# Graph layer with residual and normalisation: biases loaded as broadcasts and written into the banks by ScalarE, first x in halves

**Trace summary.** How to read it: one execution, slowest core, us unless ns; L and a number is a source line. 1 busy time by engine, 2 the same in 40 slices (tenths; PEclk the granted TensorE clock), 3 DMA queues, 4 the chain that set the end, 5 groups by cost and what they waited for, 6 DMA issues and landing times.

```text
span 59.9 us, 1306 instructions
## 1 busy us (share of the span) xinstructions
PE 49.4 (82%) x399; PEld 47.1 (79%) x399; DVE 46.6 (78%) x112; ACT 47.9 (80%) x97; POOL 35.8 (60%) x72
## 2 busy tenths in 40 slices
PE   3998999999999999999999999999999995101000
PEld 3476979999999999999999999999999976000000
DVE  0048267299999989996999999899989999996200
ACT  0835279999999999988999999998999969896000
POOL 6200000000029999899989998998999869667000
PEclk9999999999999999999999999999999999999555
DMA  0659899999999999989999998066014502636980
GB/s 0 168 149 303 240 311 298 291 290 290 290 291 291 295 296 274 277 228 314 273 316 325 349 328 260 28 175 175 5 57 132 171 0 81 180 95 171 281 241 0
DMA packets 25662, 12.79 MB, mean 214 GB/s; under 512 B 820, under 2 KB 25656, under 8 KB 25656
## 3 DMA queue, kind: packets, MB, share of 16 engines
q1 hardware_dynamic: 24712, 12.26, 76.1%
q10 hardware_dynamic: 944, 0.46, 2.7%
HBM read 8.52 MB, written 4.19 MB: 212 GB/s over the span
## 4 chain that ended last, share of the span: by engine, by line
PE 69%; DVE 18%; POOL 2%; issue 2%; ACT 1%; DVEq 0%; ACTq 0%; POOLq 0%
PE hg_ps L356 22%; PE sum_ps L371 18%; PE hg_ps L361 11%; PE xT_ps L350 10%; DVE stats L572 5%; DVE rows L566 4%; PE hg_ps L331 3%; DVE vals L561 3%; PE hg_ps L340 2%; POOL rstd L287 2%; DVE var_eps L578 1%; ACT gate L481 1%; DVE rows L586 1%; DVE xT_lo L554 1%; PE sum_ps L379 1%
## 5 line engine op out<-in xcount | busy, mean ns | idle before, releaser
L287 POOL TENSOR_TENSOR rstd<-var_eps,minus_half 128x8 f32<-128x8 f32 (+1 forms) x9 | 13.6, 1511 | 16.8 <-DVE var_eps L578 16.7
L297 POOL TENSOR_SCALAR rows<-rows,rstd,shift 128x128 f32<-128x128 f32 x44 | 19.0, 449 | 0.7
L371 PE MATMUL sum_ps<-vals,mask 128*128 128x128 f32 x128 | 17.0, 275 | 0.7 <-DVE vals L561 0.7
L356 PE MATMUL hg_ps<-wcat_hi,xT_hi 128*128 128x256 f32 x64 | 17.1, 301 | 0.0
L371 PEld LDWEIGHTS sum_ps<-vals,mask 128*128 128x128 f32 x128 | 15.6, 192 | 0.9 <-issue 0.9
L356 PE MATMUL hg_ps<-wcat_lo,xT_hi 128*128 128x256 f32 x64 | 15.8, 281 | 0.0
L473 ACT ACTIVATE hg_ps<-bias_f 128x1024 f32<-128x1024 f32 x14 | 14.5, 1035 | 0.0
L561 DVE TENSOR_TENSOR vals<-hg_ps,gate 128x512 f32<-128x512 f32 x16 | 11.0, 690 | 2.5 <-ACT gate L481 2.4
L554 DVE TENSOR_TENSOR xT_lo<-xT_ps,xT_hi 128x512 fp32r<-128x512 f32 x16 | 10.9, 680 | 2.1 <-ACT xT_hi L468 2.1
L572 DVE BATCH_NORM_STATS2 stats<-rows 128x6 f32<-128x256 f32 x32 | 12.1, 418 | 0.1
L356 PEld LDWEIGHTS hg_ps<-wcat_hi,xT_hi 128*128 128x128 f32 x64 | 12.1, 189 | 0.0
(11 more groups left out here) (41 smaller groups left out, 23.0 us busy)
## 6 DMA issues: line engine op xcount, KB each, us to landing
adj_sb<-in_adj SPq DMA_DIRECT2D x16, 256.0 KB, 5.4
rows<-in_x SPq DMA_DIRECT2D x15, 256.0 KB, 5.4
out<-rows SPq DMA_DIRECT2D x15, 256.0 KB, 2.5
rows<-in_x ACTq DMA_DIRECT2D x1, 256.0 KB, 3.0
out<-rows ACTq DMA_DIRECT2D x1, 128.0 KB, 2.9
out<-rows SPq DMA_DIRECT2D x1, 128.0 KB, 3.2
w_nat<-in_L_gnn_W_loop SPq DMA_DIRECT2D x1, 64.0 KB, 2.1
wg_nat<-in_L_gnn_Wg_loop ACTq DMA_DIRECT2D x1, 64.0 KB, 2.3
```

Of the source, the lines that this page charges most:

```text
L287: pool.tensor_tensor(of_unit(rstd, g), of_unit(var_eps, g), minus_half[:, 0:2 if g < PAIRED else 1, :], ALU.pow).then_inc(rstd_ready, 1)
L297: ts = pool.tensor_scalar(rows[:, g, b, :], rows[:, g, b, :], rstd[:, g, b:b + 1], shift[:, g, b:b + 1], ALU.mult, ALU.add)
L356: pe.matmul(hg_ps[g % 2][:, b, :, :], xT_hi[:, g % 2, b * N:(b + 1) * N], w[:, :, :], start=False, stop=True, skip_group_check=True)
L371: mm = pe.matmul(sum_ps[g % 2][:, b, :], mask[:, g % MASKS, b, :], vals[:, g % VALS, b, :], start=True, stop=True)
```

**Old kernel.**

- time, median of 3 runs: 62.13 us (61.7 to 62.37)
- the profiled execution's own time: 61.79 us
- its span in the trace: 59.9 us
- TensorE matmul busy: 49.4 us (82%)
- ScalarE busy: 47.9 us (80%)
- VectorE busy: 46.6 us (78%)
- GpSimd busy: 35.8 us (60%)
- chain that ended last, shares: TensorE 69%, VectorE 18%, GpSimd 2%
- HBM: read 8.52 MB, written 4.19 MB

**Reference program.**

```python
# x [64,128,128], adj [64,128,128] int, loop relation only (relation 1) on these inputs
def _direction(x, W, Wg, b, bg, adj, rel_ids):
    h = x @ W.T
    g = h @ Wg.T
    vals = (h[:, :, None, :] + b) * jax.nn.sigmoid(g[:, :, None, :] + bg)
    onehot = (adj[..., None] == rel_ids).astype(h.dtype)
    return jnp.einsum('bnmr,bmrd->bnd', onehot, vals)
...
out = _direction(node, W_fwd, Wg_fwd, b_fwd, bg_fwd, adj_mat, rels)
out = out + _direction(node, W_bwd, Wg_bwd, b_bwd, bg_bwd, adj_t, rels)
out = out + _direction(node, W_loop, Wg_loop, b_loop, bg_loop, adj_t, rel1)
return jax.nn.relu(out)
...
x = _layernorm(x + _L0_gnn_ref(...), axis=-1)
```

**Patch.** The two bias rows are loaded by two DMAs that broadcast each over 128 partitions into bias_f, on ScalarE's queue; the zeroed staging tiles, the bias matmuls and the spread through sum_ps are gone. TensorE opens all four banks of hg_ps with a matmul of ones, and ScalarE overwrites them with the biases: those of group 0 in two instructions, one for each bias, those of group 1 with the instruction that later groups use. The first x is loaded, transposed, copied and split in two halves of two graphs, the second half going through free columns of sum_ps, and group 0's projections are ordered by weight part. VectorE makes the rounded weight parts as well as the remainders. The loads of x run one group further ahead of those of adj. The names b_in, bg_in, banks_open, first_filled, x0_in, xT0_done and hi0_ready are new semaphores.

```diff
@@ -185,6 +185,14 @@
             eng.wait_ge(one, value)
             eng.sem_inc(waits_apart, 1)
 
+        HALF = GB // 2 * N
+
+        def first_half(i):
+            return slice(i * GB // 2, (i + 1) * GB // 2)
+
+        def first_xT(i):
+            return (xT_ps[0][:, 0:HALF], sum_ps[0][:, GB // 2:, :].rearrange("p b d -> p (b d)"))[i]
+
         def norm_pool(g):
             return NORM_POOL.get(g, (0, 1, 2, 3))
 
@@ -215,11 +223,8 @@
         @block.sync
         def _(sp):
             sp.dma_start(w_nat[:, 0, :], w_loop).then_inc(w_in, 16)
-
-            sp.wait_ge(bias_cleared, 1)
-            for row in (0, LO_ROW):
-                sp.dma_start(bias_row[row:row + 1, 0, :], b_loop).then_inc(bias_in, 16)
-                sp.dma_start(bias_row[row:row + 1, 1, :], bg_loop).then_inc(bias_in, 16)
+            for i in range(2):
+                sp.dma_start(rows[:, 0, first_half(i), :], x_g[0, :, first_half(i), :]).then_inc(x0_in[i], 16)
 
             def load_x(g):
                 sp.dma_start(rows[:, g, :, :], x_g[g]).then_inc(x_in[g], 16)
@@ -231,11 +236,10 @@
                 cut = slice(graphs[0], graphs[-1] + 1)
                 sp.dma_start(out_g[g, :, cut, :], rows[:, g, cut, :]).then_inc(stored, 16)
 
-
-            sp.wait_ge(w_in, 16)
-            for g in range(1, AHEAD):
+            load_x(1)
+            for g in range(2, AHEAD + 1):
                 load_x(g)
-                load_adj(g - 1)
+                load_adj(g - 2)
             for g in range(LAST):
                 if norm_pool(g):
                     sp.wait_ge(o_pool, through(norm_pool, g))
@@ -246,8 +250,8 @@
                 store(g, range(GB))
                 if g + AHEAD <= GROUPS:
                     load_adj(g + AHEAD - 1)
-                if g + AHEAD < GROUPS:
-                    load_x(g + AHEAD)
+                if g + AHEAD < LAST:
+                    load_x(g + AHEAD + 1)
             sp.wait_ge(o_dve, through(norm_dve, LAST))
             store(LAST, range(GB // 2))
             wait_all_stored(sp)
@@ -273,8 +277,6 @@
         @block.gpsimd
         def _(pool):
             pool.memset(ones[:, :].bitcast(F32), 1.0).then_inc(ones_ready, 1)
-            pool.memset(bias_row[:, :, :], 0.0).then_inc(bias_cleared, 1)
-            pool.memset(bias_hl[:, :, :].bitcast(F32), 0.0).then_inc(bias_cleared, 1)
             pool.memset(ident[:, :], 0.0).then_inc(ident_cleared, 1)
             pool.memset(minus_half[:, :, :], -0.5).then_inc(half_ready, 1)
             pool.wait_ge(ident_cleared, 1)
@@ -331,16 +333,6 @@
                 return pe.matmul(bank, ones[:, :], ones[:, :].unsqueeze(1).broadcast_to([128, 4, 128]),
                                  start=True, stop=True)
 
-            def keep_busy(n):
-                for _ in range(n):
-                    ones_into(hg_ps[1][:, 0:2, :, :].rearrange("p b a d -> p (b a) d"))
-
-            def add_bias(g):
-                for b in range(0, GB, 2):
-                    pe.matmul(hg_ps[g][:, b:b + 2, :, :].rearrange("p b a d -> p b (a d)"), ones[:, :],
-                              bias_hl[:, :, :].broadcast_to([128, 2, 2 * D]), start=True, stop=True,
-                              skip_group_check=True)
-
             def transpose_x(g):
                 pe.wait_ge(x_in[g], 16)
                 if g >= 2:
@@ -350,17 +342,17 @@
                     t = pe.transpose(xT_ps[g % 2][:, b * N:(b + 1) * N], rows[:, g, b, :], ident[:, :])
                 t.then_inc(xT_done, 1)
 
-            def project_hi(g):
-                for b in range(GB):
-                    for w in (wcat_hi, wcat_lo):
-                        pe.matmul(hg_ps[g % 2][:, b, :, :], xT_hi[:, g % 2, b * N:(b + 1) * N], w[:, :, :],
-                                  start=False, stop=True, skip_group_check=True)
-
-            def project_lo(g):
-                for b in range(GB):
-                    mm = pe.matmul(hg_ps[g % 2][:, b, :, :], xT_lo[:, g % 2, b * N:(b + 1) * N], wcat_hi[:, :, :],
+            def transpose_first(i):
+                pe.wait_ge(x0_in[i], 16)
+                for b in range(GB // 2):
+                    t = pe.transpose(first_xT(i)[:, b * N:(b + 1) * N], rows[:, 0, i * GB // 2 + b, :], ident[:, :])
+                t.then_inc(xT0_done[i], 1)
+
+            def project(g, graphs, w, to):
+                for b in graphs:
+                    mm = pe.matmul(hg_ps[g % 2][:, b, :, :], to[:, g % 2, b * N:(b + 1) * N], w[:, :, :],
                                    start=False, stop=True, skip_group_check=True)
-                mm.then_inc(hg_done, 1)
+                return mm
 
             def aggregate(g):
                 pe.wait_ge(mask_ready, g + 1)
@@ -373,41 +365,48 @@
                 mm.then_inc(sums_done, 1)
 
             pe.wait_ge(ones_ready, 1)
-            keep_busy(4)
+
+            for h in hg_ps:
+                for b in range(0, GB, 2):
+                    ones_into(h[:, b:b + 2, :, :].rearrange("p b a d -> p (b a) d")).then_inc(banks_open, 1)
             pe.wait_ge(ident_ready, 1)
             pe.wait_ge(wg_in, 16)
             pe.transpose(sum_ps[1][:, 0, :], wg_nat[:, 0, :], ident[:, :]).then_inc(wgT_done, 1)
             pe.wait_ge(w_in, 16)
             pe.transpose(sum_ps[0][:, 0, :], w_nat[:, 0, :], ident[:, :]).then_inc(wT_done, 1)
-            keep_busy(1)
+            transpose_first(0)
             pe.wait_ge(wgT_copied, 1)
             pe.matmul(xT_ps[1][:, 0:128], w_nat[:, 0, :], wgT[:, 0, :], start=True, stop=True)\
                 .then_inc(wprod_done, 1)
-            transpose_x(0)
-
-            pe.wait_ge(bias_rounded, 2)
-            add_bias(0)
-            pe.matmul(sum_ps[1][:, 0:2, :].rearrange("p b d -> p (b d)"), ones[:, :], bias_hl[:, 0, :],
-                      start=True, stop=True).then_inc(bias_spread, 1)
-
+
+            pe.wait_ge(wlo_ready, 1)
+            transpose_first(1)
+
+            pe.wait_ge(first_filled, 2)
+            pe.wait_ge(whi_ready, 2)
+            pe.wait_ge(hi0_ready, 1)
+            project(0, (0, 1), wcat_hi, xT_hi)
+            pe.wait_ge(hi_ready, 1)
+            project(0, (2, 3), wcat_hi, xT_hi)
             pe.wait_ge(wlo_ready, 2)
-
-            for g in range(GROUPS):
+            project(0, range(GB), wcat_lo, xT_hi)
+            transpose_x(1)
+            pe.wait_ge(lo_ready, 1)
+            project(0, range(GB), wcat_hi, xT_lo).then_inc(hg_done, 1)
+            transpose_x(2)
+
+            for g in range(1, GROUPS):
                 pe.wait_ge(hi_ready, g + 1)
 
-                if g >= 2:
-                    pe.wait_ge(bias_filled, g - 1)
-                project_hi(g)
-                if g == 0:
-                    transpose_x(1)
+                pe.wait_ge(bias_filled, g)
+                for b in range(GB):
+                    project(g, (b,), wcat_hi, xT_hi)
+                    project(g, (b,), wcat_lo, xT_hi)
                 pe.wait_ge(lo_ready, g + 1)
-                project_lo(g)
-                if g == 0:
-                    add_bias(1)
+                project(g, range(GB), wcat_hi, xT_lo).then_inc(hg_done, 1)
                 if g + 2 < GROUPS:
                     transpose_x(g + 2)
-                if g >= 1:
-                    aggregate(g - 1)
+                aggregate(g - 1)
             aggregate(LAST)
 
             pe.wait_ge(row_max_ready, 1)
@@ -451,25 +450,33 @@
         @block.scalar
         def _(act):
             act.dma_start(wg_nat[:, 0, :], wg_loop).then_inc(wg_in, 16)
-            act.dma_start(rows[:, 0, :, :], x_g[0]).then_inc(x_in[0], 16)
+            act.dma_start(bias_f[:, 0:1, :], b_loop.partition_broadcast(128)).then_inc(b_in, 16)
+            act.dma_start(bias_f[:, 1:2, :], bg_loop.partition_broadcast(128)).then_inc(bg_in, 16)
             act.wait_ge(ident_ready, 1)
             act.activation(warm[:, :], ident[:, 0:1], ACT.Sigmoid)
 
-            act.wait_ge(wT_done, 1)
-            act.activation(wcat_hi[:, 0, :], sum_ps[0][:, 0, :], ACT.Copy).then_inc(whi_ready, 1)
-            act.wait_ge(wprod_done, 1)
-            act.activation(wcat_hi[:, 1, :], xT_ps[1][:, 0:128], ACT.Copy).then_inc(whi_ready, 1)
+
+            act.wait_ge(banks_open, 4)
+            for a, landed in enumerate((b_in, bg_in)):
+                act.wait_ge(landed, 16)
+                act.activation(hg_ps[0][:, :, a, :], bias_f[:, a:a + 1, :].broadcast_to([128, GB, D]), ACT.Copy)\
+                    .then_inc(first_filled, 1)
+
+            def copy_first_hi(i):
+                act.wait_ge(xT0_done[i], 1)
+                return act.activation(xT_hi[:, 0, i * HALF:(i + 1) * HALF], first_xT(i), ACT.Copy)
 
             def copy_hi(g):
-                act.wait_ge(xT_done, g + 1)
+                act.wait_ge(xT_done, g)
                 if g >= 2:
 
                     act.wait_ge(hg_done, g - 1)
                 act.activation(xT_hi[:, g % 2, :], xT_ps[g % 2][:, :], ACT.Copy).then_inc(hi_ready, 1)
 
             def fill_bias(g):
-
```

(47 more changed lines are left out.)

**Predicted.** It took waits on DMA, VectorE, ScalarE and TensorE to bound the first nine microseconds, then TensorE alone. First projection at 5.4 us plus 2.5 put group 1 at 7.9, 1.0 earlier; x lead at most 0.1: 61.1 us, range 60.4 to 62.0.

**After the run.** Run time went up by 4.0%.

The changed kernel takes 64.69 us (64.52 to 64.82, 4 runs) against 62.25 us of the kernel before beside it (61.7 to 62.5, 4 runs). The ratio is 1.040, with a 95% interval of 1.033 to 1.048: slower by 4%. The profiled execution took 64.82 us with a span of 63.0 us; the one of before had 61.79 and 59.9, so that the two profiles lie 3.1 us apart where the medians lie 2.4 apart.

A forecast was written before the change was run, and what follows sets the result against it.

The forecast's parts named there:

- The load: Head of the kernel, ScalarE's queue: last bias load issued near 1.5 us lands about 3 us later at worst, near 4.3 us.
- The start: From bias landing near 4.3 us, a half-bank fill of about 0.6 us and half x copy of 0.4: first projection about 5.4.
- Group 0: From first projection to group 1's: 0.4 us until x's second half, then TensorE steps, 2.5 us; group 1 near 7.9 us.
- The three pieces of bias work: TensorE before group 1: first-pair bias matmuls with wait 0.74 us, spread into sum_ps 0.12, second pair 0.47; removing them takes out 1.33.
- The other side: Before first projections: TensorE idles, runs half rate a microsecond or two, broadcasts land near 5 us; about 62.9 us; over 1% slower: 0.09.
- The rest: From group 1 on, TensorE alone: nearly any start earlier than 8.88 us comes off the end; the tail moves along unchanged.

**Why the prediction was wrong.**

The main cause of the 4% is the two broadcast loads of the biases, each of which reads one 512-byte row 128 times. They landed 4.1 and 4.9 us after their issue, and the halves of the first x beside them took 4.1 us. With loads of the same size from 128 different rows in their place, and nothing else changed, they landed in 2.7 and 2.8 us, group 1 started at 8.10 us instead of 11.94 in the profiled execution, and the median fell from 64.69 to 62.38 us, level with the kernel before. (The four fastest of the ten executions took 61.1 us, a ratio of 0.984, 0.978 to 0.989.) The late landings cost twice: the second bias held up the first projection to 7.60 us, and the first half of x left TensorE idle for 1.0 us from 3.8 us on, after which it ran at half rate until about 11.5 us.

The prediction forecast 61.1 us, by group 1 starting at 7.9 us. It started 4.0 us later than that, at 11.94: 2.2 us by the later first projection (7.60 against 5.4) and 1.8 us by the longer group 0 (4.34 against 2.5). The steps:

- The load. It took the second bias to land 3 us after its issue at worst, near 4.3 us, because a load of x four times its size had done so on that queue. It landed at 6.53 us, 4.87 us after the issue. This is the step that failed first, by 2.2 us. The size was compared and the source pattern wasn't: broadcast and plain loads carry the same bytes, but here not in the same time.
- The start. From landing to first projection it had 1.1 us, and 1.07 us were measured (6.53 to 7.60). With the plain loads the first projection started at 5.56 us, near the 5.4 us predicted.
- Group 0. It priced group 0 at 2.5 us. It took 2.54 us with the plain loads and 4.34 us in the changed kernel, because TensorE was at half rate. This is the second step that failed: the sum put the idle time at nothing. The three pieces of bias work, 1.33 us on the chain of before, are gone; with the plain loads group 1 came 0.78 us ahead of before, where the prediction had 1.0.
- The other side. It named idle time before the projections, half rate and loads landing near 5 us together, and priced them at 62.9 us, as less likely than no change. The mechanism was the right one and its price too small: the loads landed 1.5 us later than even this allowed for, and half rate lasted through all of group 0. An idle stretch of 1.0 us put into the kernel before, in place of one dummy matmul and with the old loads, cost 3.2% (2.3 to 4.1).
- The rest. That a shift ahead of group 1 comes off or onto the end one for one held exactly: 3.06 us at group 1, 3.06 at group 13, 3.1 in the span. The tail moved along unchanged.

Against the kernel before, the 3.06 us by which group 1 starts later divide into 1.57 us by the later first projection and 1.49 us by the longer group 0. They aren't independent. With the loads behind the biases held back the start was 1.2 us earlier and the time 1.0 us shorter; with TensorE kept busy group 1 came 1.7 us earlier in the profile and the median 1.4 us; with both the median was 63.56 us, no better than either alone, and in its profile TensorE was at half rate until near 9.6 us though no gap was over 0.2 us.

What stays open: how the 128 reads of one row are slow, since only the landing times, the packets and the idle DMA engines were seen; and when exactly TensorE's rate rises. In the three kernels with an idle stretch of 1 us before 5 us the profiled rise came between 10 and 11.6 us, and none of their twelve executions took under 63.0 us; without one it came before 4.6 us in two profiles, near 7.6 in one and near 9.6 in two. Part of the changed kernel's idle stretch is also its own order: the weight product stood behind the transposes of the late x half, until 5.33 us, though its operand was copied by 3.95. That order alone was not changed in any run.

**What to carry to other kernels.**

Price a DMA by its source pattern as well as by its bytes; a broadcast of one small row over 128 partitions belongs where nothing waits for it, and whoever puts one at the head of a kernel should read the landing of its neighbours too. When a start-up is rearranged, look for the first stretch in which TensorE would stand idle: before its rate has risen, one idle microsecond here cost 2 us (64.27 against 62.14 us). Matmuls that seem wasted, as the bias matmuls did, can be what keeps the engine from such a gap.

**What the runs showed of the hardware.**

- Two 64 KB loads that read one 512-byte row 128 times landed in 4.1 and 4.9 us beside other loads and in 3.4 and 3.7 us with none queued behind; from 128 rows it was 2.7 and 2.8 us. With nothing queued behind them, the DMA engines were busy for 0.67 of the time from 3.0 to 4.6 us, while both broadcasts and both halves of x were pending, against 0.94 with the loads from 128 rows.
- Keeping TensorE busy isn't a sure way to the early rise: with no gap over 0.2 us it was still at half rate at 8 us in the profiled executions of two kernels, and dummy matmuls at half rate delayed the first projection from 5.56 to 7.13 us.
- One idle stretch of 1.0 us at 3.9 us, before the rate had risen, moved the rise from before 4.6 us to about 10 us and put the first work of group 1 off by 2.70 us.
- The granted clock read 1.00 in stretches in which the matmuls were spaced for 1.2 GHz; early in a profile the spacing is the surer reading.
